# Moving three small loads from SyncE's queue to ScalarE's queue

### What does this kernel compute?

```python
def _L0_conv_ref(x, gamma):                  # xp: x as (b, c, w, h)
    p = xp.reshape(b, c, w * h)
    s = einsum('bcn,bnd->bcd', p, swapaxes(p, 1, 2))    # 256x256 Gram matrix per image
    m = softmax(s, axis=-1)
    n = einsum('bnc,bcd->bnd', swapaxes(p, 1, 2), m)
    return gamma * n + x                     # put back in the layout of x

def _L1_conv_ref(x, w1, b1, w2, b2):
    # covariance of a 48x48 crop, its matrix square root by 5 Newton-Schulz steps, mean of a row
    y = mean(sqrt_of_cov, axis=-1).reshape(b, 1, 1, c)
    y = relu(conv3x3_same(y, w1, b1))        # on one pixel: the middle tap alone
    y = sigmoid(conv3x3_same(y, w2, b2))
    return y * x

x = x + _L0_conv_ref(_gn(x), gamma)
x = x + _L1_conv_ref(_gn(x), w1, b1, w2, b2)
```

### What does the change do?

The three load instructions leave SyncE's program and stand, unchanged otherwise, in ScalarE's program, behind its last rounding of `x` and ahead of its wait for the channel sums. They still count up the same semaphore, for which VectorE and TensorE wait.

```diff
@@ def _(sp): @@
             for i, (t0, n) in enumerate(LOADS):
                 sp.dma_start(xs[:, t0:t0 + n, :], x_rows[:, t0:t0 + n, :]).then_inc(x_in[i], 16)
-                if i == 7:
-                    sp.dma_start(b1c[:, :], b1.rearrange("(k p) -> p k", p=P),
-                                 allow_slow_non_contiguous=True).then_inc(small_in, 16)
-                    sp.dma_start(b2c[:, :], b2.rearrange("(k p) -> p k", p=P),
-                                 allow_slow_non_contiguous=True).then_inc(small_in, 16)
-                    sp.dma_start(gam[:, :], gamma.rearrange("(a n) -> a n", a=1).broadcast_to([P, 1])).then_inc(small_in, 16)
@@ def _(act): @@
                 copy(half_of(gr)[:, :, 0:C], group_x(gr)).then_inc(h_done, 1)
+            act.dma_start(b1c[:, :], b1.rearrange("(k p) -> p k", p=P),
+                          allow_slow_non_contiguous=True).then_inc(small_in, 16)
+            act.dma_start(b2c[:, :], b2.rearrange("(k p) -> p k", p=P),
+                          allow_slow_non_contiguous=True).then_inc(small_in, 16)
+            act.dma_start(gam[:, :], gamma.rearrange("(a n) -> a n", a=1).broadcast_to([P, 1])).then_inc(small_in, 16)
             act.wait_ge(e["psum_done"], 1)
             copy(accp[:, 0:2 * C], ROW[:, :]).then_inc(e["psum_read"], 1)
```

### Where does the old version spend its time?

How to read it: one execution, slowest core, us unless ns; L and a number is a source line. 1 busy time by engine, 2 the same in 40 slices (tenths; PEclk the granted TensorE clock), 3 DMA queues, 4 the chain that set the end, 5 groups by cost and what they waited for, 6 DMA issues and landing times.

```text
span 214.7 us, 3728 instructions; the slowest of 8 cores (212.7 to 214.7 us)
## 1 busy us (share of the span) xinstructions
PE 197.6 (92%) x1502; PEld 141.7 (66%) x1502; DVE 160.9 (75%) x280; ACT 94.9 (44%) x130; POOL 40.3 (19%) x48
## 2 busy tenths in 40 slices
PE   2788997899999978999998999999999999999993
PEld 2333433344344866764466888899988888888882
DVE  4469768999993897799578665577498999955552
ACT  3345545737741395478783776677351000000000
POOL 3000000000000012100000100000049999993000
PEclk9999999999999999999999999999999999999999
DMA  6999599999999991205659389899965999999975
GB/s 171 257 324 308 182 340 311 339 320 336 251 198 159 226 197 24 64 15 101 119 96 210 66 163 170 166 175 209 157 137 218 372 327 340 347 350 343 355 273 217
DMA packets 63057, 47.96 MB, mean 223 GB/s; under 512 B 55872, under 2 KB 56384, under 8 KB 61376
## 3 DMA queue, kind: packets, MB, share of 16 engines
q1 hardware_dynamic: 61168, 40.90, 76.1%
q10 hardware_dynamic: 1872, 6.82, 9.2%
HBM read 17.30 MB, written 16.78 MB: 159 GB/s over the span
## 4 chain that ended last, share of the span: by engine, by line
PE 57%; DVE 6%; ACT 1%; issue 1%; DVEq 0%
PE TP L865 16%; PE G L865 8%; PE ROW L865 7%; PE X L865 4%; PE G L882 3%; PE MAT L865 3%; PE COL L890 2%; PE X L882 2%; PE G L1004 2%; PE COL L985 2%; PE X L985 2%; PE G L1005 1%; PE MAT L985 1%; PE ROW L896 1%; PE ROW L993 1%; ACT work L436 1%
## 5 line engine op out<-in xcount | busy, mean ns | idle before, releaser
L943 PE MATMUL G<-parts 128*128 128x512 f16 x96 | 36.9, 385 | 2.9 <-DVE parts L575 2.6
L575 DVE TENSOR_TENSOR parts<-xs,parts 128x1024 f16<-128x1024 f32 x24 | 28.6, 1221 | 10.4 <-ACT parts L394 10.4
L394 ACT ACTIVATE parts<-xs 128x1024 f16<-128x1024 f32 x24 | 24.3, 1051 | 22.3 <-DMA xs<-in_x 22.3
L944 PE MATMUL G<-parts 128*128 128x384 f16 x96 | 31.5, 328 | 0.0
L394 ACT ACTIVATE kept<-xs 128x1024 f16<-128x1024 f32 x26 | 26.9, 1048 | 4.8 <-DMA xs<-in_x 4.8
L523 DVE TENSOR_TENSOR kept<-xs,kept 128x1024 f16<-128x1024 f32 x18 | 22.0, 1224 | 9.2 <-ACT kept L394 9.1
L388 POOL TENSOR_TENSOR xs<-xs,rest 128x512 f32<-128x512 f32 x14 | 17.9, 1276 | 28.2 <-DVE wf L806 28.2
L943 PEld LDWEIGHTS G<-parts 128*128 128x128 f16 x96 | 9.4, 98 | 19.2 <-DVE parts L575 6.1
L865 PE MATMUL TP<-wsp,xs 128*128 128x256 f16 x180 | 21.9, 272 | 0.0
L865 PEld LDWEIGHTS TP<-wsp,xs 128*128 128x128 f16 x180 | 17.6, 100 | 3.2 <-issue 0.4
L865 PE MATMUL G<-wf,xs 128*128 128x256 f16 x156 | 18.2, 273 | 0.0
(11 more groups left out here) (232 smaller groups left out, 328.2 us busy)
## 6 DMA issues: line engine op xcount, KB each, us to landing
xs<-in_x SPq DMA_DIRECT2D x13, 1024.0 KB, 22.5
out<-xs SPq DMA_DIRECT2D x18, 512.0 KB, 7.4
out<-xs ACTq DMA_DIRECT2D x13, 512.0 KB, 7.6
xs<-in_x SPq DMA_DIRECT2D x6, 512.0 KB, 9.1
out<-xs SPq DMA_DIRECT2D x2, 256.0 KB, 2.8
xs<-kept SPq DMA_TRANSPOSE x26, 4.6
kept<-in_L_conv_w SPq DMA_DIRECT2D x16, 16.0 KB, 1.8
kept<-in_L_conv_w SPq DMA_DIRECT2D x1, 256.0 KB, 2.7
```

The costliest lines, as they stand in the source:

```text
L394: copy = lambda o, i: nc.scalar.activation(o, i, ACT.Copy)
L575: tt(half_of(gr)[:, :, C:2 * C], x_g, half_of(gr)[:, :, 0:C], ALU.subtract).then_inc(l_done, 1)
L943: mm(G0[:, :], h[:, 0:P], h, **io)
L944: last = mm(G1[:, 0:3 * P], h[:, P:C], h[:, P:2 * C], **io)
```

### How long did it take before?

| | us |
|---|---|
| time, median of 3 runs (lowest to highest) | 216.23 (215.89 to 216.35) |
| profiled execution, its own time | 216.76 |
| span of its slowest core (cores: 212.7 to 214.7) | 214.7 |
| TensorE busy | 197.6 (92%) |
| VectorE busy | 160.9 (75%) |
| ScalarE busy | 94.9 (44%) |
| issue of the loads of b1, b2, gamma on SyncE's queue, from 5.88 | 0.71, 0.76, 1.09 |
| loads of `x`: eight issued 0.81 to 5.84, eleven from 8.58 to 31.04 | |
| last rounding of `x` on ScalarE (L394) | 60.46 to 61.52 |
| last low part on VectorE (L575) | ends 66.41 |

### What was predicted before the run?

The prediction took stage one to be bound by the arrival of x, with about 1.9 us lost behind the small loads and the added issues off the path: 216.2 less 2.0 gives 214.2 us, range 213.2 to 215.8.

### Faster or slower?

New time over old: 0.9919, so faster.

| | before | after |
|---|---|---|
| time, median (us) | 216.23 | 214.35 |
| lowest and highest of 7 runs after (us) | | 213.22 to 215.16 |
| ratio, with its 95% interval | | 0.9919 (0.9896 to 0.9942) |
| profiled execution, its own time (us) | 216.76 | 215.16 |
| span of its slowest core (us) | 214.7 (core 6) | 213.1 (core 0) |

What follows compares the result with a forecast made beforehand.

Steps and rivals of the forecast that it cites:

- Stage one is bound by the arrival of `x`, and the small loads tear a hole in it: Stage one: ScalarE waits for loads of x; small loads behind the eighth leave DMA engines 13% busy, 9 GB/s, 24-25 us.
- About 1.9 us are lost there, perhaps more: At the ninth load of x, behind the small loads: about 1.9 us lost, so later x should land that much earlier.
- perhaps more: Stream of x: the gain might exceed 1.9 us, as the eighth load looks a little late too; no size given.
- The single step on one core that the prediction read it from: ScalarE's starts on x: eighth to ninth load 5.16 us (25.84 to 31.00), against a next pace of 3.24 us.
- the 2.0 us that the forecast took off: Whole kernel: the total gain expected, 216.2 less 2.0, or 214.2 us.
- Nearly all of it reaches the end: VectorE nearly gapless to 66.4 us, TensorE behind it: nearly all the gain reaches the Gram matrix's end and the serial chain.
- ScalarE's three issues are hidden: ScalarE from 61.5 us: issues cost up to 2.6 us, within a 7.0 us wait for TensorE's channel sums.
- The feared way to a slower kernel: Gamma, issued about 61 us among transposes, lands near 82, wanted at 79: 3 us wait, about 217.1 us; chance slower 0.07.

### Why was the prediction right?

The main cause of the outcome: the three small loads consisted of 640 packets of 4 bytes (two biases of 256 values, one to a packet, and gamma repeated for 128 partitions), and these took the DMA engines' time out of the stream of `x`, which stage one waits for. With the loads left in their place on SyncE's queue, but reading the same tensors as one row each, the kernel took 213.51 us where the kernel before took 215.67 us on the same chip, a ratio of 0.9891 (0.9857 to 0.9925), and so gave the whole gain without any move. With the loads doubled in place it took 218.52 us in its profiled execution, a ratio of 1.0130 (1.0096 to 1.0164). The totals of the queues on the profile pages show the packets too: with the change 688 moved from SyncE's queue to ScalarE's (61,168 to 60,480, and 1,872 to 2,560), which are the 640 and 16 more for each of the three loads.

Point by point:

- *Stage one is bound by the arrival of `x`, and the small loads tear a hole in it.* Right. Between 24 and 25 us the engines of the slowest core moved 9 GB/s before the change; after it they moved 352 GB/s. On one and the same core, 613 tiny packets in 5 us displaced 0.86 MB. And the arrival does set the pace: on every core, before and after, gamma's use starts 46.4 to 46.9 us behind ScalarE's start on the tenth load of `x`.
- *About 1.9 us are lost there, perhaps more.* Right in size, in part by luck. From the seventh to the tenth load of `x` the mean of the cores fell from 11.80 to 10.05 us, that is by 1.75 us; in the two variants that also rid the stream of the tiny packets (loads behind `x` on SyncE's queue, loads as rows) it was 9.5 us, so some 0.5 us of it differ from trace to trace. The single step on one core that the prediction read it from, eighth to ninth load, was a lucky choice: after the change the pace is uneven too (5.03, then 2.46 us on the slowest core), and the core that it was read on gained not 1.9 but 3.56 us at gamma's use, the others 0.43 to 2.48 us. The reason for the "perhaps more" was wrong: the eighth load was taken to be late because of the small loads, but it came no earlier without them (mean start 26.06 us before, 26.43 us after). So the last 0.1 of the 2.0 us that the forecast took off has no source.
- *Nearly all of it reaches the end.* Right. VectorE's last low part ends 1.83 us earlier on the slowest cores (66.41 and 64.58 us), gamma's use starts 1.84 us earlier (1.58 us in the mean of the cores), and the median fell by 1.88 us, from 216.23 to 214.35. The slowest core is another one after the change, so these differences are between two cores.
- *ScalarE's three issues are hidden.* Right, but mis-sized: put at up to 2.6 us from 61.5 us on, they took 0.45, 0.49 and 0.50 us, partly while ScalarE still rounded `x`, in a wait that lasts until 66.70 us.
- *The feared way to a slower kernel, gamma landing 20.9 us after its issue among the transposes.* It did not come: 4.4 us, at about 63 us, for a use at 79.24 us. With the loads behind `x` on SyncE's queue it took 18.2 us, and issued early on ScalarE's queue 21.9 us, so the long landing goes with the `x` that the engines still have to move, ahead of it or beside it.

One reading of the mechanism, which was written down ahead of the runs and not in the prediction, was wrong: that the loads hurt because `x` stood behind them in one queue. Issued early on ScalarE's queue, with `x` alone on the other, they cost the whole gain (ratio 1.0029, 1.0008 to 1.0051). In six microseconds the engines took 257 packets of `x` and 257 tiny ones. And left on SyncE's queue, but behind the last load of `x`, they cost nothing (ratio 0.9895, 0.9862 to 0.9929). The change did two things: it put the loads on another queue, and it let the engines carry them when `x` was in. Only the second shows in the time.

The Trainium skill, page "DMA: Bandwidth & Descriptors", section "Issuing engines are not separate DMA queues", says that DMAs started by different engines run on the same 16 DMA engines and interleave there. This case agrees, with the 257 packets against 257. The Trainium skill, same page, section "Rules for kernel authors", says that a non-contiguous last dimension becomes one descriptor per element. This case agrees for the two biases, whose 512 values are 512 of the 640 packets: the hole held 613 tiny packets, and the same stretch 28 to 32 where the loads were moved or made rows.

What stays open is where the time of a tiny packet goes. By the hole it is about 60 ns for each on its engine (an estimate from 2.5 us of missing data on one core and 640 packets on 16 engines; 45 ns by the 1.8 us that the mean of the cores lost), but the DMA share shows the engines only 13% busy between 24 and 25 us, so most of it is not in the packets' own records. The change and the variant with the loads behind `x` on SyncE's queue were not run side by side, so a difference of some tenths of a microsecond between them is open too.

### What carries over to other kernels?

Count the packets of a load, not its bytes: 2.5 KB in 640 packets displaced 0.86 MB of `x` on one core here, and 0.62 MB in the mean of the eight. Look for a dip of the DMA rate inside a stream that the kernel waits for, with hundreds of tiny packets in it. Here the loss was won back either by moving the loads behind the stream or by loading them as rows. Another engine's queue did not shield the stream, as the engines served the two queues in turn. And read such a gain over all cores: one core gained 3.56 us here, another 0.43, and the time fell by 1.88.

### What did the runs show of the hardware that was not expected?

A core moved `x` faster while its neighbour stalled. With the small loads doubled, the windows of core 2 and then of core 3, in the same stretch:

```profile
26.00:28.00 2.00, 2.00 (x12) 0.88 (x10) 2.00 (x3) 0.24 (x1) 0.00 (x0) 1.00 0.19 34
```

```profile
26.00:28.00 2.00, 2.00 (x17) 0.72 (x16) 2.00 (x3) 0.00 (x0) 0.00 (x0) 1.00 1.02 422
```

Core 3 moves 422 GB/s while core 2 moves 34, and core 7 moves 418 while core 6 moves 25; with the tiny packets out of the stream, the mean rate of the cores from 22 to 33 us was 336 to 345. A limit that two cores share would fit, but is not shown: in the kernel before, a core reached 434 GB/s from 26 to 27 us, right behind its own hole, with its neighbour at 353.

The issue of a small load also took longer with more queued ahead of it on its own queue: behind the last load of `x`, gamma's issue held SyncE for 5.41 us, against 1.09 us in the kernel before and 0.50 us on ScalarE's queue, which carried nothing ahead of the small loads. Issued there early, with `x` under way on the other queue, it took 0.55 us.
